# A mixture-of-experts kernel on 8 cores: the product of gates and down biases as one split product of 73 rows

## The chip, the cores and the metric

The kernel runs on the 8 cores of one Trainium2 chip, one program on all of them with different data. Each core has a matrix engine (PE), a vector engine (DVE), a scalar engine (ACT), a general engine (POOL) and a queue for transfers (SP), which run on their own and meet at semaphores. The metric is the time of the slowest core, in microseconds, lower is better.

## What is computed

The input is 2 x 2048 tokens of 256 features. The four layers are attention, a mixture of experts, a gated layer and the same mixture of experts again; each works on the normalised input and is added to it. All inputs are f32. The mixture of experts is the part around the change:

```python
scores = softmax(xt @ gate_w.T + gate_b)
top_w, top_i = top_k(scores, 2)
gate_dense = sum(one_hot(top_i, 8) * top_w[..., None], axis=1)
def expert(w1e, b1e, w3e, b3e, w2e, b2e):
    h = silu(xt @ w1e.T + b1e) * (xt @ w3e.T + b3e)
    return h @ w2e.T + b2e
y = einsum('etd,te->td', vmap(expert)(w1, b1, w3, b3, w2, b2), gate_dense)
z = (silu(xt @ ws1.T + bs1) * (xt @ ws3.T + bs3)) @ ws2.T + bs2
return y + z
```

The down biases b2 of the eight experts, each weighted with its gate, and bs2 with weight 1 add up to one small product for each token: 9 gates (the ninth is 1) by a 9x256 table.

## The kernel before

Each core owns 512 query tokens. Attention runs in 72 steps over blocks of 128 keys and four groups of heads. At a step, PE makes scores, ACT takes exponentials, POOL masks them, and PE multiplies them with values two steps later; between these, PE makes score products whose row maxima DVE takes (three PSUM banks in rotation). In steps set by a table, ACT and POOL also split the experts' weights in a high and a low part, since products run as three f32r products of parts (`three`).

The feed-forward part runs in four phases of ten units: phases 0 and 1 are the first mixture of experts for the two halves of 256 tokens, phases 2 and 3 the second. A unit `u` is one expert (units 8 and 9 of a phase are the shared expert's halves). For each, `up(u)` makes 24 products; ACT applies silu, DVE multiplies (`hf`), ACT rounds to the high part, DVE (phase 0) or POOL (later) subtracts for the low part (`hh`). PE runs `down(u)` two units later: two token tiles, six products each. DVE adds the result, weighted with the gate, to `x`. The gated layer (`gate_stage`) runs inside phases 1 and 2.

The order on each engine is the order of the code. Gates are computed by DVE (`route_next`), transposed by PE (`gates_t`, into the bank `misc`), copied by ACT (`gate_out`) to `gate_t`, and used in `down` of unit 8, where the bias product opens the accumulation:

```python
if e == EXP:
    pe.matmul(o, gate_t[ph % 2][:, ts], b2[:, :], start=True, stop=False)
```

Both operands are plain f32; `b2` holds 9 rows. The queue of SP loads the experts' weights one after the other, in the order of the code.

Of the kernel before, what the change touches and what calls it, by code (L numbers as in the profile page):

```python
# [6 lines left out]
P = 128  # L7
B, N, D = 2, 2048, 256
# [10 lines left out]
EXP = 8  # L19
NE = 10  # L20
NST = 16
DW = D + 2 * NST
GW = DW + EXP
EPS = 1e-5
NEG = -1e30

# [167 lines left out]
LN0_STD, LN0_TR, LN0_HIGH = LAST1 + 7, LAST1 + 11, LAST1 + 11  # L194

OUT_LOW_AT = LAST0 - 4


NPH = 4
# [22 lines left out]
def build(nc, xk_in, xq_in, krow_in, live_in, wqkv_in, uqkv_in, sqkv_in, wproj_in, uproj_in, sproj_in,  # L222
# [11 lines left out]
    with ctx:  # L234
        def sb(name, shape, dt=f32, stack=ctx):
            return stack.enter_context(nc.sbuf_tensor(name, shape, dt))

        def sem(name):
            return ctx.enter_context(nc.semaphore(name))
# [13 lines left out]
        b13 = sb("b13", [P, 2, NE * KC])  # L253
        gb = sb("gb", [P, HT, EXP])
        rev = sb("rev", [P, HT, EXP])
        gate = [sb(f"gate{i}", [P, HT, NE]) for i in range(2)]
        lg = sb("lg", [P, HT, EXP])
        lgt = sb("lgt", [EXP, HALF])
        sc = sb("sc", [P, HT, EXP])
# [57 lines left out]
        keys.close()  # L317
        for e in range(2, 7):
            expert_weights(e, ctx)
        b2 = sb("b2", [EXP + 1, D])  # L320
        bd = sb("bd", [P, DW])
        sb("keys_rest", [P, NPAIR * N - 5 * 6 * KC * D - D - DW])

# [8 lines left out]
        hh = [[sb(f"hh{i}{h}", [P, KC, HALF], f32r) for h in range(2)] for i in range(2)]  # L334
        xtf = [[sb(f"xtf{i}{h}", [P, KC, HALF], f32r) for h in range(2)] for i in range(2)]
        xnf = [sb(f"xnf{i}", [P, HT, D]) for i in range(2)]
        gate_t = [sb(f"gate_t{i}", [EXP + 1, HALF]) for i in range(2)]
        u1 = sb("u1", [P, HT, D])


# [40 lines left out]
        for e in (7, 8, 0, 1):  # L381
# [54 lines left out]
        s_dp, s_dz, s_dbc, s_dab, s_de, s_dl, s_dr, s_dx = (  # L436
            sem(n) for n in ("s_dp", "s_dz", "s_dbc", "s_dab", "s_de", "s_dl", "s_dr", "s_dx"))
        s_out = sem("s_out")

        block = ctx.enter_context(nc.Block())  # L440

# [23 lines left out]
        def _(sp):  # L465
# [106 lines left out]
            load_queries(2)  # L572
            load_expert(1)
            load_keys(3, slice(0, N), s_kg[3])
            sp.dma_start(b13[:, :, :], b13_in).then_inc(s_ffnc, 16)
            sp.dma_start(gb[:, :, :], gb_in[None, None, :].to_broadcast([P, HT, EXP])).then_inc(s_ffnc, 16)
            for g in range(NG - 1):
# [10 lines left out]

            sp.wait_ge(s_s2, NSTEP * 2)
            load_expert(6)  # L590
            sp.dma_start(b2[:, :], b2_in).then_inc(s_bias, 16)
            sp.dma_start(bd[:, :], bd_in[None, :].to_broadcast([P, DW])).then_inc(s_bias, 16)
            sp.wait_ge(s_pv, NSTEP)
            for e in range(7, NE):
# [9 lines left out]
        def _(pool):  # L604
# [73 lines left out]
            pool.memset(rden[:, :], 1.0).then_inc(s_pconst, 1)  # L678
            for e in range(EXP):
                pool.memset(rev[:, :, e], float(EXP - e)).then_inc(s_pconst, 1)  # L680
            for i in range(2):
                pool.memset(gate[i][:, :, EXP:NE], 1.0).then_inc(s_pconst, 1)


            pool.wait_ge(s_sig, 15)
# [43 lines left out]
        def _(act):  # L729
# [114 lines left out]
            for k in range(NSTEP):  # L844
                g, j, _, end = STEPS[k]
                w0, _ = step_cols(k)
                if k >= PRING:
                    act.wait_ge(s_pv, k - PRING + 1)
                if joined(k):
                    act.wait_ge(s_s2, 2 * k + 2)  # L850
                    both = ps2[j % 2][:, :, :].rearrange("p r (s c) -> p (r s) c", c=MINW)
                    act.activation(pr[k % PRING][:, :, w0:end], both[:, :, w0 - end + MINW:MINW],  # L852
                                   ACT.Exp, scale=exp_scale[:, 0:1]).then_inc(s_ex2, 2)
                else:
                    for r in range(2):
                        act.wait_ge(s_s2, 2 * k + r + 1)
                        act.activation(pr[k % PRING][:, 2 * r:2 * r + 2, w0:CH], ps2[r][:, :, w0:CH],  # L857
                                       ACT.Exp, scale=exp_scale[:, 0:1]).then_inc(s_ex2, 1)
                for i in SLOTS[k]:
                    if STREAM[i][1] == "turn":  # L860
                        transposed_max(i)
                if k in PREP:
                    piece_high(PREP[k])
                g, at = g - 1, k - g * KT
                if g >= 0 and at == (F_HIGH if g < NG - 2 else F_HIGH_NEXT):
                    act.wait_ge(s_am, g + 1)
                    act.activation(ah[g][:, :], rdb[:, :], ACT.Copy).then_inc(s_ah, 1)
                if k == HALF_HIGH_AT:
                    last_high(0)
                if k == LN0_HIGH:  # L870
                    split_high(NSEQ)
# [8 lines left out]

            def gate_out(a):
                act.wait_ge(s_gt, a + 1)
                act.activation(gate_t[a % 2][:, :], misc[0:EXP + 1, 0:HALF], ACT.Copy).then_inc(s_gts, 1)

            def softplus(c):

# [53 lines left out]
        def _(pe):  # L940
# [258 lines left out]
            def gates_t(a):  # L1199
                pe.wait_ge(s_gate, a + 1)  # L1200
                for t in range(HT):
                    mm = pe.transpose(misc[0:EXP + 1, t * P:(t + 1) * P], gate[a % 2][:, t, 0:EXP + 1], ident[:, :])
                mm.then_inc(s_gt, 1)

            def gate_stage(c):
# [29 lines left out]
            def down(u):  # L1235
                ph, e = divmod(u, NE)
                pe.wait_ge(s_hlo, u + 1)
                if u >= 2:
                    pe.wait_ge(s_acc, u - 1)
                if e == EXP:  # L1240
                    pe.wait_ge(s_gts, ph + 1)
                    pe.wait_ge(s_bias, 32)
                for t in range(HT):
                    ts = slice(t * P, (t + 1) * P)
                    o = py[u % 2][:, t * D:(t + 1) * D]
                    if e == EXP:
                        pe.matmul(o, gate_t[ph % 2][:, ts], b2[:, :], start=True, stop=False)
                    for kk in range(KC):
                        mm = three(o, hh[u % HRING][0][:, kk, ts], hh[u % HRING][1][:, kk, ts], whi[e][:, 2, kk, :], wlo[e][:, 2, kk, :],
                                   kk == 0 and e != EXP, kk == KC - 1)  # L1250
                mm.then_inc(s_y, 1)
# [44 lines left out]
        def _(dve):  # L1296
# [168 lines left out]
            for k in range(NSTEP):  # L1465
# [7 lines left out]
                if 0 <= g < NG - 2:  # L1473
                    if at == F_RECIP:
                        dve.wait_ge(s_dg, (g + 1) * HPG * 16)
                        dve.reciprocal(dsum[:, :], dsum[:, :]).then_inc(s_rd, 1)
                    if at == F_SPREAD:
                        dve.wait_ge(s_pconst, 1)
                        dve.wait_ge(s_rg, (g + 1) * HPG * 16)
                        spread(g, slice(0, CH), 0)  # L1480
                if k == OUT_LOW_AT:
                    dve.wait_ge(s_wph, 1)
                    dve.scalar_tensor_tensor(wpl[:, :, :], wp_raw[:, :, :], scl2[:, 1:2], wph[:, :, :].bitcast(f32),
                                             ALU.mult, ALU.subtract).then_inc(s_wpl, 1)
# [54 lines left out]
            def route_next(a):  # L1539
# [4 lines left out]
                if a >= 2:  # L1544

                    dve.wait_ge(s_gt, a - 1)
                    dve.wait_ge(s_acc, (a - 1) * NE)
                dve.tensor_tensor(gate[a % 2][:, :, 0:EXP], sc[:, :, :], eq[:, :, :], ALU.mult).then_inc(s_gate, 1)

            def add_expert(u):  # L1550
                ph, e = divmod(u, NE)
# [8 lines left out]

            def gate_inputs(c):
                dve.wait_ge(s_dp, c + 1)
                dve.wait_ge(s_bias, 32)
                for t in range(HT):
                    i = dve.tensor_tensor(zt[:, t, :], pd[t][:, 0:DW], bd[:, :], ALU.add)
                i.then_inc(s_dz, 1)
# [49 lines left out]
            dve.wait_ge(s_pconst, 1 + EXP + 2)  # L1616
            for u in range(NU):
                ph, e = divmod(u, NE)
                if ph == 0 and e == 4:
                    normalise(LN_OF_PH[1])  # L1620
                if ph in (1, 2):
# [117 lines left out]
```

## Time and profile before

| | |
|---|---|
| median of 3 runs | 407.55 us (406.04 to 407.83) |
| the profiled execution | 406.84 us |
| its span on the slowest core (core 1) | 404.9 us; the others 402.4 to 404.8 |
| PE, DVE, ACT, POOL busy | 93%, 65%, 55%, 37% of the span |

The span runs from the first to the last instruction of a core; the time of the execution is 1.9 us more. A busy PE is not a PE at its peak, since matmuls overlap; starts tell more than durations. The four phases take the time from about 222 us to the end.

### The profile page before, as it was taken

The numbers are of one execution on the slowest core, as the hardware profiler recorded it, in microseconds if no ns is written. First come the engines' busy times: TensorE is split into PE (matmuls) and PEld (weight loads), VectorE is DVE, ScalarE is ACT, GpSimd is POOL, SyncE is SP. The second block draws the span as 40 slices with busy tenths as digits, with TensorE's granted clock in tenths as the row PEclk, the third lists the DMA queues.
The fourth block names the chain that finished last, engine by engine and source line by source line (L and its number), as shares of the span: only waits on it lengthen the run. The fifth ranks groups of instructions, "written<-read, shape, count | busy, mean of one in ns | idle before, by whom it ended". The sixth has DMA issues, their size and how long they took to land.

```text
span 404.9 us, 7499 instructions; the slowest of 8 cores (402.4 to 404.9 us)
## 1 busy us (share of the span) xinstructions
PE 376.7 (93%) x2786; PEld 304.0 (75%) x2786; DVE 264.6 (65%) x654; ACT 223.4 (55%) x390; POOL 151.8 (37%) x216
## 2 busy tenths in 40 slices
PE   0679889999999999999999999999999999999996
PEld 0458778675555564555488999999999999999995
DVE  2377756788888988926337876576945688464433
ACT  1658534257777777768857753546354464443330
POOL 6465034044523543552157590131431414322331
PEclk9989989759999999999999999999999999999999
DMA  6866848269612002030073000000000000000000
GB/s 167 196 199 182 253 124 170 50 182 231 130 40 80 1 3 81 1 123 36 0 185 145 1 2 2 0 2 2 1 2 2 0 2 2 0 16 13 0 2 26
DMA packets 14167, 26.87 MB, mean 66 GB/s; under 512 B 3275, under 2 KB 7716, under 8 KB 13732
## 3 DMA queue, kind: packets, MB, share of 16 engines
q1 hardware_dynamic: 13522, 26.22, 24.2%
q8 instruction: 22, 0.36, 0.4%
q10 hardware_dynamic: 610, 0.18, 0.3%
q14 instruction: 13, 0.11, 0.1%
HBM read 18.99 MB, written 5.78 MB: 61 GB/s over the span
## 4 chain that ended last, share of the span: by engine, by line
PE 75%; DVE 13%; ACT 6%; issue 3%; DMA 2%; POOL 1%; DVEq 0%; ACTq 0%; POOLq 0%
PE bank L1062 9%; PE ps L943 9%; PE ps L944 8%; PE ps L945 8%; PE bank L1105 6%; PE bank L943 6%; PE ps L1082 5%; PE bank L945 5%; PE bank L944 5%; PE ps L1085 4%; DVE part L1403 3%; PE bank L1108 2%; PE ps L963 2%; DMA x<-xq_in 2%; DVE hf L1636 1%
## 5 line engine op out<-in xcount | busy, mean ns | idle before, releaser
L943 PE MATMUL ps<-xtf,whi 128*128 128x256 f32 x320 | 91.2, 285 | 1.4 <-DVE hf L1636 1.4
L944 PE MATMUL ps<-xtf,whi 128*128 128x256 f32 x320 | 90.5, 283 | 0.0
L945 PE MATMUL ps<-xtf,w_lo 128*128 128x256 f32 x320 | 90.5, 283 | 0.0
L726 POOL TENSOR_TENSOR hh<-hf,hh 128x512 fp32r<-128x512 f32 x30 | 39.4, 1314 | 107.7 <-ACT hh L919 107.7
L1062 PE MATMUL bank<-kp,qp 97*128 97x512 f32 x144 | 60.3, 455 | 3.2 <-DVE part L1403 1.8
L943 PEld LDWEIGHTS ps<-xtf,whi 128*128 128x128 f32 x320 | 61.3, 192 | 2.2 <-POOL w_lo L629 1.0
L944 PEld LDWEIGHTS ps<-xtf,whi 128*128 128x128 f32 x320 | 61.4, 192 | 0.0
L945 PEld LDWEIGHTS ps<-xtf,w_lo 128*128 128x128 f32 x320 | 61.4, 192 | 0.0
L919 ACT ACTIVATE hh<-hf 128x512 fp32r<-128x512 f32 x40 | 25.3, 632 | 63.2 <-DVE hf L1636 63.1
L1403 DVE TENSOR_REDUCE part<-bank 128x1 f32<-128x512 f32 x84 | 53.8, 685 | 8.8 <-PE bank L1062 8.6
L1636 DVE SCALAR_TENSOR_TENSOR hf<-ps,b,sil 128x256 f32<-128x256 f32 x80 | 35.0, 478 | 37.0 <-PE ps L945 23.9
L857 ACT ACTIVATE pr<-ps,exp_scale 128x1024 f32<-128x1024 f32 (+7 forms) x48 | 42.1, 925 | 17.0 <-PE ps L1085 16.8
L1558 DVE SCALAR_TENSOR_TENSOR x<-bank,gate,x 128x256 f32<-128x256 f32 x80 | 34.9, 478 | 20.8 <-PE bank L945 20.8
L629 POOL TENSOR_TENSOR w_lo<-w_raw,whi 128x256 fp32r<-128x256 f32 x60 | 45.5, 780 | 5.7 <-ACT whi L747 5.6
L909 ACT ACTIVATE sil<-ps,b 128x256 f32<-128x256 f32 x80 | 33.3, 468 | 24.1 <-PE ps L945 23.8
L943 PE MATMUL bank<-whi,hh 128*128 128x256 f32 x160 | 46.6, 292 | 0.0
L852 ACT ACTIVATE pr<-ps,exp_scale 128x1024 f32<-128x1024 f32 (+7 forms) x48 | 38.0, 802 | 14.9 <-PE ps L1082 14.1
L1062 PEld LDWEIGHTS bank<-kp,qp 97*128 97x128 f32 x144 | 28.2, 204 | 23.3 <-DVE part L1403 13.0
L944 PE MATMUL bank<-w_lo,hh 128*128 128x256 f32 x160 | 45.3, 283 | 0.0
L945 PE MATMUL bank<-whi,hh 128*128 128x256 f32 x160 | 45.2, 283 | 0.0
L693 POOL TENSOR_SCALAR_AFFINE_SELECT pr<-pr 128x128 f32<-128x128 f32 x64 | 20.9, 330 | 62.6 <-ACT pr L857 39.0
L1400 DVE CUSTOM_DVE_ANT_0 bank<-bank,mask_max 128x512 f32<-128x512 f32 x60 | 40.4, 713 | 4.6 <-PE bank L1062 4.1
(217 smaller groups left out, 698.7 us busy)
## 6 DMA issues: line engine op xcount, KB each, us to landing
w_raw<-wffn_in SPq DMA_DIRECT2D x10, 768.0 KB, 7.6
k_split<-kst SPq DMA_DIRECT2D x8, 512.0 KB, 4.1
kp<-k_split SPq DMA_DIRECT2D x6, 512.0 KB, 14.7
xs<-xk_in SPq DMA_DIRECT2D x4, 512.0 KB, 12.4
qp<-q_split SPq DMA_DIRECT2D x24, 64.0 KB, 3.9
kp<-kst SPq DMA_DIRECT2D x24, 64.0 KB, 2.1
kp<-k_split SPq DMA_DIRECT2D x3, 384.0 KB, 7.4
q_split<-kst SPq DMA_DIRECT2D x2, 512.0 KB, 3.3
```

Source lines behind the costliest of these rows:

```text
L629: pool.tensor_tensor(piece_of(wlo, wd_lo, piece), piece_of(wraw, wd_raw, piece), piece_of(whi, wd_hi, piece).bitcast(f32), ALU.subtract).t ...
L726: pool.tensor_tensor(hh[u % HRING][1][:, :, :], hf[u % 2][:, :, :], hh[u % HRING][0][:, :, :].bitcast(f32), ALU.subtract).then_inc(s_hlo, 1)
L852: act.activation(pr[k % PRING][:, :, w0:end], both[:, :, w0 - end + MINW:MINW], ACT.Exp, scale=exp_scale[:, 0:1]).then_inc(s_ex2, 2)
L857: act.activation(pr[k % PRING][:, 2 * r:2 * r + 2, w0:CH], ps2[r][:, :, w0:CH], ACT.Exp, scale=exp_scale[:, 0:1]).then_inc(s_ex2, 1)
L943: pe.matmul(out_ap, lh, rh, start=start, stop=False)
L944: pe.matmul(out_ap, lh, rl, start=False, stop=False)
L945: return pe.matmul(out_ap, ll, rh, start=False, stop=stop)
L1062: pe.matmul(psum[:, :], qp[g % RING][0:MROW, query_place(h), s * P:(s + 1) * P], kp[0:MROW, (HPG * g + h) // 2, c * CH:(c + 1) * CH], star ...
L1400: dve.tensor_tensor_reduce(out=ring[i % RING][:, :], in0=ring[i % RING][:, :], in1=mask_max[:, :], scale=1.0, scalar=-3e38, op0=ALU.add, o ...
L1403: dve.tensor_reduce(part[g % 2][:, h, s, c:c + 1], ring[i % RING][:, :], AX.X, ALU.max).then_inc(s_mx, 1)
L1558: i = dve.scalar_tensor_tensor(xs_, py[u % 2][:, t * D:(t + 1) * D], gate[ph % 2][:, t, e:e + 1], xs_, ALU.mult, ALU.add)
L1636: i = dve.scalar_tensor_tensor(hf[u % 2][:, k, :], ps2[u % 2][:, 1, k * HALF:(k + 1) * HALF], b13[:, 1, KC * e + k:KC * e + k + 1], sil[u ...
```

## The change

The table of biases and the gates are each split in a high part (rounded to f32r) and a low part. The parts stand side by side in three blocks of 32 rows: the table as high, low, high, and the gates as high, high, low. One f32r product over 73 rows (two blocks of 32 and 9 rows of the third, with zeros between) then is the sum of the three products of parts. It needs: the gates written three times (DVE, one instruction), a transpose of 73 columns, a copy of 73 rows (ACT), a subtraction on the last nine rows (DVE, `gates_low`), and, once, three transfers of the table, a rounding copy (ACT) and a subtraction (DVE) at attention step 28 (`B2_AT`), and cleared tiles (POOL).

```diff
+BPART = 32
+BROWS = 2 * BPART + EXP + 1
...
+B2_AT = KT + 12
...
             load_keys(3, slice(0, N), s_kg[3])
+            sp.wait_ge(s_b2z, 1)
+            for i in range(3):
+                sp.dma_start(b2_raw[i * BPART:i * BPART + EXP + 1, :], b2_in).then_inc(s_b2, 16)
...
             load_expert(6)
-            sp.dma_start(b2[:, :], b2_in).then_inc(s_bias, 16)
...
+            pool.memset(b2_raw[:, :], 0.0).then_inc(s_b2z, 1)
             for i in range(2):
-                pool.memset(gate[i][:, :, EXP:NE], 1.0).then_inc(s_pconst, 1)
+                pool.memset(gate[i][:, :, :], 0.0).then_inc(s_b2z, 1)
+                pool.wait_ge(s_b2z, i + 2)
+                pool.memset(gate[i][:, :, :].rearrange("p t (c w) -> p t c w", w=BPART)[:, :, :, EXP:NE], 1.0).then_inc(s_pconst, 1)
...
+                if k == B2_AT:
+                    act.wait_ge(s_b2, 3 * 16)
+                    act.activation(b2[:, :], b2_raw[:, :], ACT.Copy).then_inc(s_b2h, 1)
...
                 act.wait_ge(s_gt, a + 1)
-                act.activation(gate_t[a % 2][:, :], misc[0:EXP + 1, 0:HALF], ACT.Copy).then_inc(s_gts, 1)
+                act.activation(gate_t[a % 2][0:BROWS, :], misc[0:BROWS, 0:HALF], ACT.Copy).then_inc(s_gth, 1)
...
-                    mm = pe.transpose(misc[0:EXP + 1, t * P:(t + 1) * P], gate[a % 2][:, t, 0:EXP + 1], ident[:, :])
+                    mm = pe.transpose(misc[0:BROWS, t * P:(t + 1) * P], gate[a % 2][:, t, 0:BROWS], ident[:, :])
...
                     pe.wait_ge(s_gts, ph + 1)
-                    pe.wait_ge(s_bias, 32)
+                    pe.wait_ge(s_b2l, 1)
...
-                        pe.matmul(o, gate_t[ph % 2][:, ts], b2[:, :], start=True, stop=False)
+                        pe.matmul(o, gate_t[ph % 2][0:BROWS, ts], b2[0:BROWS, :], start=True, stop=False)
...
+                if k == B2_AT:
+                    dve.wait_ge(s_b2h, 1)
+                    low_rows = slice(BPART, BPART + EXP + 1)
+                    dve.tensor_tensor(b2[low_rows, :], b2_raw[low_rows, :], b2[low_rows, :].bitcast(f32), ALU.subtract).then_inc(s_b2l, 1)
...
+            def gates_low(a):
+                rows_ = slice(2 * BPART, BROWS)
+                dve.wait_ge(s_gth, a + 1)
+                dve.tensor_tensor(gate_t[a % 2][rows_, :], misc[rows_, 0:HALF], gate_t[a % 2][rows_, :].bitcast(f32), ALU.subtract).then_inc(s_gts, 1)
...
+                if e == GATES_AT[ph] + 1:
+                    gates_low(ph)
```

The order of instructions on PE stays as it was; its line numbers move, and the bias product is `L1261` in place of `L1247`. Two places on other engines get an instruction more. On ACT at attention step 28, with the exponentials of steps 27 to 30, the transposed maxima and their transfer, before the change:

```order
L852 ACTIVATE pr0<-ps2_1,exp_scale 128x4x160 [waits s_s2,s_pv]
L852 ACTIVATE pr1<-ps2_0,exp_scale 128x4x128 [waits s_s2,s_pv]
L831 ACTIVATE mneg_t<-bank5 16x128 [waits s_mt,s_m1]
L833 DMA qp2<-mneg_t 1x16x128 [waits s_mts]
L867 ACTIVATE ah0<-rdb 128x512 [waits s_am]
L852 ACTIVATE pr2<-ps2_1,exp_scale 128x4x96 [waits s_s2,s_pv]
L852 ACTIVATE pr0<-ps2_0,exp_scale 128x4x64 [waits s_s2,s_pv]
```

The same place on ACT after the change:

```order
L863 ACTIVATE pr0<-ps2_1,exp_scale 128x4x160 [waits s_s2,s_pv]
L863 ACTIVATE pr1<-ps2_0,exp_scale 128x4x128 [waits s_s2,s_pv]
L842 ACTIVATE mneg_t<-bank5 16x128 [waits s_mt,s_m1]
L844 DMA qp2<-mneg_t 1x16x128 [waits s_mts]
L877 ACTIVATE b2<-b2_raw 96x256 [waits s_b2]
L881 ACTIVATE ah0<-rdb 128x512 [waits s_am]
L863 ACTIVATE pr2<-ps2_1,exp_scale 128x4x96 [waits s_s2,s_pv]
L863 ACTIVATE pr0<-ps2_0,exp_scale 128x4x64 [waits s_s2,s_pv]
```

The rounding of the table stands behind the transfer of the maxima and ahead of the rounding of the outputs (`ah0`).

On DVE in phase 1, between unit 2 and unit 3, where `xtf01` is the low part of the input of the gated layer, after the change (before it, the row of `gate_t1` is not there):

```order
L1583 SCALAR_TENSOR_TENSOR x<-bank4,gate1,x 128x256 [waits s_acc,s_gate,s_y]
L1583 SCALAR_TENSOR_TENSOR x<-bank4,gate1,x 128x256
L1339 TENSOR_TENSOR xtf01<-bank7,xtf00 128x512 [waits s_xhi]
L1573 TENSOR_TENSOR gate_t1<-bank6,gate_t1 9x256 [waits s_gth]
L1663 SCALAR_TENSOR_TENSOR hf1<-ps2_1,b13,sil1 128x256 [waits s_hhi,s_hlo,s_silu,s_upb]
```

The subtraction comes right behind that low part and ahead of the gated product of unit 3. PE's gate stage waits for both.

## Rows read from the trace of the kernel before

**Rows 1.** The page: busy time by engine; busy tenths of the DMA engines, 40 slices.

```profile
PE 376.7 (93%) x2786; PEld 304.0 (75%) x2786; DVE 264.6 (65%) x654; ACT 223.4 (55%) x390; POOL 151.8 (37%) x216
...
DMA  6866848269612002030073000000000000000000
```

**Rows 2.** All waits of PE from 222 us on: total us, times, longest.

```profile
PE ps L943 <- DVE hf L1636: 0.5, 3, 0.2
PE bank L963 <- DVE xnf L1319: 0.2, 1, 0.2
```

**Rows 3.** PE in time order around the bias product: start, duration in us, line.

```profile
256.24 0.28 PE L944 MATMUL ps<-xtf,whi 128*128 128x256 f32 x1
256.36 0.28 PE L945 MATMUL ps<-xtf,w_lo 128*128 128x256 f32 x1
256.56 0.69 PE L1247 MATMUL bank<-b,gate_t 9*128 9x256 f32 x2
257.19 0.39 PE L943 MATMUL bank<-whi,hh 128*128 128x256 f32 x1
257.41 0.28 PE L944 MATMUL bank<-w_lo,hh 128*128 128x256 f32 x1
...
398.08 0.28 PE L945 MATMUL bank<-whi,hh 128*128 128x256 f32 x1
...
399.14 0.28 PE L944 MATMUL bank<-w_lo,hh 128*128 128x256 f32 x1
```

**Rows 4.** PE in time order where products of 97 rows meet those of 128.

```profile
37.65 0.28 PE L945 MATMUL ps<-wq_hi,xt 128*128 128x256 f32 x1
37.77 0.63 PE L1062 MATMUL bank<-kp,qp 97*128 97x512 f32 x2
38.24 0.39 PE L943 MATMUL bank<-xt,wq_hi 128*128 128x512 f32 x1
```

**Rows 5.** A low half on POOL, and the first matmul that reads it.

```profile
264.31 1.30 POOL L726 TENSOR_TENSOR hh<-hf,hh 128x512 fp32r<-128x512 f32 x1 [3.41 <-ACT hh L919]
...
273.31 0.28 PE L943 MATMUL bank<-whi,hh 128*128 128x256 f32 x1
```

**Rows 6.** Loads of weights for transposes, by shape: busy us, mean ns.

```profile
L963 PEld LDWEIGHTS bank<-ident,xnf 128*128 128x128 f32 x20 | 2.3, 140 | 0.5 <-DVE xnf L1319 0.5
...
L1202 PEld LDWEIGHTS bank<-ident,gate 128*9 128x9 f32 x8 | 0.7, 91 | 0.1
```

**Rows 7.** ACT, DVE and PE in time order around attention step 28.

```profile
140.88 0.41 ACT L747 ACTIVATE whi<-w_raw 128x256 fp32r<-128x256 f32 x1
...
143.54 0.53 ACTq L833 DMA_DIRECT2D qp<-mneg_t  x1
...
143.84 0.69 DVE L1403 TENSOR_REDUCE part<-bank 128x1 f32<-128x512 f32 x1 [0.25 <-PE bank L1062]
...
144.65 0.94 ACT L852 ACTIVATE pr<-ps,exp_scale 128x384 f32<-128x384 f32 x2
...
145.28 0.39 PE L1082 MATMUL ps<-qp,kp 98*128 98x256 f32 x1
```

**Rows 8.** DVE and PE in time order at the gate stage of phase 1.

```profile
270.43 0.69 DVE L1325 TENSOR_TENSOR xtf<-bank,xtf 128x512 fp32r<-128x512 f32 x1 [0.65 <-ACT xtf L739]
...
271.72 0.30 PE L943 MATMUL bank<-wd_hi,xtf 128*128 128x288 f32 x1
```

**Rows 9.** POOL in time order, from the clears to the first mask.

```profile
80.94 0.53 POOL L678 MEMSET rden<- 128x512 f32 x1
...
82.75 2.85 POOL L686 TENSOR_SCALAR wph<-wp_raw,scl 128x1024 fp32r<-128x1024 f32 x1 [0.95 <-DVE scl L1365]
86.53 0.32 POOL L693 TENSOR_SCALAR_AFFINE_SELECT pr<-pr 128x128 f32<-128x128 f32 x1 [0.92 <-ACT pr L857]
```

**Rows 10.** SP's issues in time order, after the keys of the last group.

```profile
91.72 0.43 SPq L576 DMA_DIRECT2D gb<-gb_in  x1
114.95 2.65 SPq L503 DMA_DIRECT2D qp<-q_split  x6
```

More of the change, by code:

```diff
@@ L255, in build @@
         rev = sb("rev", [P, HT, EXP])
-        gate = [sb(f"gate{i}", [P, HT, NE]) for i in range(2)]
+        gate = [sb(f"gate{i}", [P, HT, 3 * BPART]) for i in range(2)]
+        b2_raw = sb("b2_raw", [3 * BPART, D])
+        b2 = sb("b2", [3 * BPART, D], f32r)
         lg = sb("lg", [P, HT, EXP])
@@ L319, in build @@
             expert_weights(e, ctx)
-        b2 = sb("b2", [EXP + 1, D])
         bd = sb("bd", [P, DW])
-        sb("keys_rest", [P, NPAIR * N - 5 * 6 * KC * D - D - DW])
+        sb("keys_rest", [P, NPAIR * N - 5 * 6 * KC * D - DW])
         sig = ExitStack()
@@ L336, in build @@
         xnf = [sb(f"xnf{i}", [P, HT, D]) for i in range(2)]
-        gate_t = [sb(f"gate_t{i}", [EXP + 1, HALF]) for i in range(2)]
+        gate_t = [sb(f"gate_t{i}", [3 * BPART, HALF], f32r) for i in range(2)]
         u1 = sb("u1", [P, HT, D])
@@ L438, in build @@
         s_out = sem("s_out")
+        s_b2z, s_b2, s_b2h, s_b2l, s_gth = (sem(n) for n in ("s_b2z", "s_b2", "s_b2h", "s_b2l", "s_gth"))
         block = ctx.enter_context(nc.Block())
@@ L1547, in route_next @@
                     dve.wait_ge(s_acc, (a - 1) * NE)
-                dve.tensor_tensor(gate[a % 2][:, :, 0:EXP], sc[:, :, :], eq[:, :, :], ALU.mult).then_inc(s_gate, 1)
+                shape = [P, HT, 3, EXP]
+                dve.tensor_tensor(gate[a % 2][:, :, :].rearrange("p t (c w) -> p t c w", w=BPART)[:, :, :, 0:EXP],
+                                  sc[:, :, :].unsqueeze(2).to_broadcast(shape), eq[:, :, :].unsqueeze(2).to_broadcast(shape), ALU.mult).then_inc(s_gate, 1)
+            def gates_low(a):
+                rows_ = slice(2 * BPART, BROWS)
+                dve.wait_ge(s_gth, a + 1)
+                dve.tensor_tensor(gate_t[a % 2][rows_, :], misc[rows_, 0:HALF], gate_t[a % 2][rows_, :].bitcast(f32), ALU.subtract).then_inc(s_gts, 1)
             def add_expert(u):
@@ L1562, in gate_inputs @@
                 dve.wait_ge(s_dp, c + 1)
-                dve.wait_ge(s_bias, 32)
+                dve.wait_ge(s_bias, 16)
                 for t in range(HT):
```

## The prediction

> **What bounds the kernel now.** I read the page first, then the PE's waits, then the PE in order of time around the product that changes. The page has the PE busy for 93% of the span, far ahead of DVE, ACT and POOL [rows 1]. That figure alone proves little, because a pipelined PE can look busy while it is held up. So I looked at what it waited for from 222 us to the end, the stretch in which the four feed-forward phases run. It waited 0.7 us in all [rows 2]. In that stretch the other engines do not set the pace; an instruction that PE no longer issues there is time off the end, as long as nothing else becomes late.
>
> The product sits in that stretch eight times: four phases, two tiles of 128 tokens each. In order of time, the reader should look at the starts and not at the durations, which overlap. Two neighbouring matmuls of 256 columns start 0.12 us apart, as at 256.24 and 256.36. Around the bias product the starts are 256.36 (last of the matmuls before), 256.56 (the bias product, recorded as two passes), 257.19 (first matmul of the expert) and 257.41 (the second) [rows 3]. From the first to the last of these is 1.05 us. Without a bias product it would be two steps, 0.24. The product thus costs 0.81 us: 0.08 beyond a step to get in, 0.63 for two passes, 0.10 beyond a step to get out. The eight places give 0.81 or 0.82 each; the last runs from 398.08 to 399.14 [rows 3]. Eight of them are 6.5 us.
>
> **The change, part by part.**
>
> *PE, the product.* One matmul with both operands f32r, 73 rows deep and 256 columns wide, takes the place of the plain f32 one. No f32r product of 73 rows is in the trace. From below, it cannot be cheaper than the step of the other f32r products of 256 columns, 0.12. From above I let it keep both gaps and one of the two passes: 0.08 + 0.31 + 0.10 = 0.49. The nearest rows are the attention products of 97 rows, also f32r and also not the full 128: one starts 0.12 after a 128-row product of 256 columns, with no gap, and two of 512 columns hold the next 128-row product off by 0.47, or 0.235 each, twice the step of half the columns [rows 4]. So fewer rows open no gap, and the gaps of today go with the plain f32 operands. I take 0.12. Saving: 0.815 - 0.12 = 0.695 each, eight times **5.56 us**; by the upper bound 8 x 0.325 = 2.6.
>
> The Trainium skill has a rule against this on the page "TensorEngine Tiling (Array Packing)", section Key Properties: changing the tiling mode drains TensorE. If 73 rows counted as another mode than 128, a drain would stay on both sides; that is a rival below. The rows of 97 speak against it: no drain shows there.
>
> *Is the freed time used?* After a product, PE goes on to work of the next expert. It needs the low half of the hidden tile from POOL and the gated product from DVE. Those are early: POOL has the low half for one unit ready at 264.31 + 1.30 = 265.61, and the matmul that reads it starts at 273.31 [rows 5]. A phase that is 1.4 us shorter at its ninth expert does not use up 7.7 us. I count the saving in full.
>
> *PE, the transposes of the gates.* Eight of them load 73 columns of weights in place of 9. A load of 9 columns lasts 91 ns, one of 128 columns 140 [rows 6]. So each costs between 0 and 0.05 us, together 0 to 0.4; part of the load lies under the matmul before. I take **0.1**.
>
> *ACT at attention step 28.* The bias rows are rounded by one extra copy of 96x256. The nearest row is a copy of 128x256, 0.41 [rows 7]. It stands behind the transposed maxima and their DMA, and ahead of the rounding of the outputs and of the exponentials from 144.65. Queued behind it are therefore the exponentials of steps 29 and 30, and PE's scores at 145.28 follow the first of these with hardly any slack: that one would end some 0.6 after 144.65 [rows 7]. So PE slips here, by 0 (if a later wait gives it back) to 0.41. I take **0.2**.
>
> *DVE at the same step.* The low part (9x256) waits for that copy. ACT is done with issuing the DMA at about 144.1, the copy ends at about 144.5 and the low part at about 144.85, whereas DVE now takes its next maximum at 143.84 [rows 7]. That maximum is late by 1 us, but three PSUM banks are in rotation for the maxima, and DVE waits for PE ahead of it even now (0.25). I count nothing; if the rotation ran dry, the price would be up to 1.0.
>
> *DVE in the phases.* Four new subtractions of 9x256 read PSUM. One of 128x512 takes 0.69 [rows 8], so half the columns cost between 0.35 and 0.69; I take 0.45. They wait for ACT's copy of the gates, but so does the next thing in DVE's queue, since the sigmoid-weighted tile it needs comes behind that copy on ACT. In phases 1 and 2 there is a price to check: PE's gate stage overwrites the bank that the subtraction reads and now waits for it. The subtraction starts when the low part of the normalised input ends, 270.43 + 0.69 = 271.12, and ends near 271.57; the gate stage starts at 271.72 [rows 8]. It fits with 0.15 to spare. At the upper price it would be 0.1 late, in two phases. With the wider gate multiplication on DVE (48 elements in place of 16) I put **0.1** on this, 0 to 0.3.
>
> *POOL and SP.* POOL clears 96x256 and twice 128x192 and writes the ones behind waits. A clear of 128x512 takes 0.53, so these are some 0.3 + 0.4, and 0.3 for the waits: 1.0. POOL stands idle 0.95 ahead of the projection weights and 0.92 ahead of the first mask [rows 9]: nothing. Without that cover the first mask, and PE's first values, would be 1.0 late. SP issues three small transfers more, some 0.43 each, shortly ahead of the one at 91.72, behind which it issues nothing until 114.95 [rows 10]. One transfer of the same rows goes from behind the loads of the experts. Nothing waits for these.
>
> **Sum.** -5.56 + 0.1 + 0.2 + 0.1 = -5.16 us. The profiled execution took 406.84 us (span 404.9), so it would come to 401.7. It lies 0.7 below the median of the runs, 407.55, from which the same sum gives **402.4 us**, and that is my number.
>
> **The rivals.**
>
> 1. *The gaps stay.* PE stops on both sides of the 73-row product as it does today. With a pass of 0.12 the product costs 0.30, the saving is 8 x 0.515 = 4.1, net -3.7, 403.8; with 0.49, net -2.2, 405.3. For it: the gaps are there today. Against it: the entry to 97 rows is gap-free [rows 4].
>
> 2. *The saving is given back.* What follows the shorter products waits instead, so that PE stands where it did: 407.55 + 0.4 = 408 at worst, 406.5 if a quarter is kept. For it: a few waits on the gated product exist [rows 2]. Against it: 0.7 us of them in 183 us, and 7.7 us of lead [rows 5].
>
> 3. *Slower: step 28 waits for a transfer.* ACT now waits there for the bias rows to land. These are issued behind the weights of an expert and the keys of a group. If they landed after about 144, the exponentials would stand still, and PE with them; landing more than 5.2 us later, after 149, makes the kernel slower than before. At 152 it would be 410. For it: they share a queue with large loads. Against it: from the twelfth of the 40 slices to the wait, from about 111 us on, the DMA engines are busy two tenths or less [rows 1], which leaves them some 30 us.
>
> **How the numbers follow.** The forecast gets 0.76, the gaps that stay 0.12, the saving given back 0.08, the late transfer 0.04. The predicted time is that of the forecast alone. The low end, 401.0: all offsets at nothing give 402.0, and the runs of before reach 1.5 below their median, of which I allow 1.0. The high end, 404.4: the offsets at their upper bounds (0.4 + 0.4 + 0.3 = 1.1 in place of 0.4) give 403.1, and the milder half of rival 1 reaches 403.8, with the rest for the spread of the runs. What lies outside is the harder half of rival 1 and rivals 2 and 3, under 0.2. A measurement of this kernel can tell about 0.5% (2.0 us) from no change. Faster by more than that is under 405.5: the forecast and nearly all of rival 1, 0.87; within it 0.09; slower 0.04.
>
> **What the profile of the changed kernel would show.** The product once for each tile, eight records and not sixteen, its start 0.12 after the matmul before, and 0.12 to the matmul behind; four starts that now span 1.05 would span 0.36. PE's waits after 222 us still near 1 us. At step 28 the scores about 0.3 later than the rest of the stage explains; the gate stage starting with no wait for the subtraction. I am wrong if gaps show on both sides of the product, if PE's waits in the phases grow by several us, or if ACT waits for a transfer at step 28.

## The result and the profile after

The changed kernel took 401.88 us in the median of four runs (400.7 to 402.11), the kernel before 406.8 in the same job (405.68 to 407.83). The ratio is 0.9879, with a 95% interval from 0.9853 to 0.9904: 4.9 us less. Forecast were -5.16 and, counted from a median of 407.55, 402.4. The profiled execution took 400.7 us, with a span of 399.0.

For smaller differences than the runs can resolve I use two stretches, read on each core from the starts of its instructions: the **attention** (first exponential to first silu of ACT) and the **phases** (first silu to the start of DVE's last addition to x). The second repeats to 0.1 us on all eight cores. In four of the single runs further below (the routing, the bias rows at two places, 41 rows, the logits) cores 4 to 7 show a slightly lower clock and phases up to 0.7 us longer, so for these four the cores 0 to 3 count.

| stretch, us | before | after |
|---|---|---|
| phases | 188.8 to 188.9 | 184.0 |
| attention, on cores of its shorter / longer kind | 128.0 / 128.8 | 128.2 / 129.0 |

In both kernels the attention has one of two lengths, 0.8 apart, depending on the core (one core of the kernel before lies between, at 128.5). So the phases gave 4.85 and the attention took back 0.15 to 0.2 at either length: about -4.65 in the traces. The following rows are PE in order of time around the product, on core 7 of the changed kernel, at the first of the eight. The columns are start, duration, engine, line and operation.

```profile
255.28 0.28 PE L959 MATMUL ps<-xtf,w_lo 128*128 128x256 f32 x1
255.40 0.28 PE L1261 MATMUL bank<-b,gate_t 73*128 73x256 f32 x1
255.52 0.28 PE L957 MATMUL bank<-whi,hh 128*128 128x256 f32 x1
255.64 0.28 PE L958 MATMUL bank<-w_lo,hh 128*128 128x256 f32 x1
```

Read the starts: 0.12 to the product and 0.12 behind it, a span of 0.36 where [rows 3] have 1.05. The product costs one step, at the last of the eight too (392.74, 392.86, 392.98), and there are eight records of it, not sixteen. On the page PE has 2778 instructions in place of 2786, and DVE is busy 4.6 us more [rows 1]:

```profile
PE 369.4 (93%) x2778; PEld 300.1 (75%) x2778; DVE 269.2 (67%) x659; ACT 223.3 (56%) x391; POOL 152.0 (38%) x219
```

Eight products at -0.695 are -5.56, but the phases are only 4.85 shorter. PE's waits from 221 us on (in all, times, longest) show none of it; they stand as in [rows 2], and none of them lies between 260 and 270 us, where the first loss will be found:

```profile
PE ps L957 <- DVE hf L1663: 0.5, 3, 0.2
PE bank L977 <- DVE xnf L1333: 0.2, 1, 0.2
```

The starts of the first product of each phase do show it. Core 0 of the changed kernel has the rows below, and the fourth at 391.27: intervals of 48.06, 47.76 and 40.78.

```profile
254.67 0.28 PE L1261 MATMUL bank<-b,gate_t 73*128 73x256 f32 x1
302.73 0.28 PE L1261 MATMUL bank<-b,gate_t 73*128 73x256 f32 x1
350.49 0.28 PE L1261 MATMUL bank<-b,gate_t 73*128 73x256 f32 x1
```

Before they were 49.03, 49.02 and 42.14 on the same core. Each interval holds two products and should be shorter by 1.39. It is shorter by 0.97, 1.26 and 1.36: 0.42 and 0.13 are lost in the first two. What lies outside the three intervals, the stretch up to the first product and the one from the seventh to the end, holds the last two products and is shorter by 1.27 in place of 1.39: 0.1 is lost there.

**Where it is lost in phase 1.** First PE on core 7, where the transposes of the gated layer's input begin:

```profile
265.60 0.28 PE L959 MATMUL bank<-whi,hh 128*128 128x256 f32 x1
265.93 0.67 PE L977 MATMUL bank<-ident,xnf 128*128 128x128 f32 x4
266.44 0.38 PE L1216 MATMUL bank<-ident,gate 128*73 128x128 f32 x2
```

The step to L977 is 0.33 where its neighbours have 0.12, and the four transposes take 0.51. They read xnf, which DVE makes. DVE's rows up to it, same core:

```profile
256.93 0.88 DVE L1663 SCALAR_TENSOR_TENSOR hf<-ps,b,sil 128x256 f32<-128x256 f32 x2 [2.49 <-ACT sil L923]
...
258.89 0.97 DVE L1553 TENSOR_TENSOR sc<-sc,mx 128x16 f32<-128x16 f32 x1
...
261.94 0.87 DVE L1583 SCALAR_TENSOR_TENSOR x<-bank,gate,x 128x256 f32<-128x256 f32 x2
...
265.38 0.73 DVE L1333 TENSOR_SCALAR xnf<-x,mv,rstd 128x256 f32<-128x256 f32 x2
```

A row without brackets has no idle time ahead of it. From hf at 256.93 to xnf DVE now runs without a stop (from one short operation to the next it leaves 0.04 at most). In the kernel before, it stood idle three times in this chain, waiting for PE (two of them below, core 1; the third is 0.49 ahead of the second addition):

```profile
259.75 0.88 DVE L1558 SCALAR_TENSOR_TENSOR x<-bank,gate,x 128x256 f32<-128x256 f32 x2 [0.88 <-PE bank L945]
...
262.70 0.88 DVE L1636 SCALAR_TENSOR_TENSOR hf<-ps,b,sil 128x256 f32<-128x256 f32 x2 [0.34 <-PE ps L945]
```

PE came sooner, the slack of 1.71 us in DVE's chain was used up, and DVE became what PE waits for. One short operation, the multiplication of 128x16 at 258.89, also takes 0.97 where its successors take 0.17; POOL's subtraction of 128x512 runs from 258.55 to 259.84, and the two end together. In the kernel before, the same multiplication began just behind that subtraction and took 0.18. The Trainium skill lists, on the page "GPSIMD Engine Reference", section 1. Specifications, that the SBUF interfaces are shared with VectorE, with contention for instructions of two SBUF inputs. The traces agree: over all thirteen of this case and all cores, 1032 DVE operations with two inputs in SBUF and 128x16 results begin more than 0.3 us before the end of a POOL subtraction of 256 or 512 columns, and every one of them ends 0.03 to 0.04 after it. In the same position, reductions and reciprocals of one input take 0.17 at most (1112 of them) and additions with one input in PSUM 0.18 at most (133).

The stretched multiplication is what makes DVE late, by a sum over rows that no run isolates. By their starts, DVE's three stops cost 1.84, and xnf's first tile ended 0.16 earlier than PE needed: 2.00 of slack. The two shorter products use 1.39 of it, the multiplication 0.79 and the wider multiplication of the gates 0.03, together 2.21. PE's step is 0.21 longer. The products alone would have fitted.

**The gate stage.** Rows of DVE, then of PE, core 7, answering [rows 8]:

```profile
268.35 0.69 DVE L1339 TENSOR_TENSOR xtf<-bank,xtf 128x512 fp32r<-128x512 f32 x1 [0.67 <-ACT xtf L750]
269.07 0.42 DVE L1573 TENSOR_TENSOR gate_t<-bank,gate_t 9x256 fp32r<-9x256 f32 x1
```

```profile
269.41 0.28 PE L959 MATMUL ps<-xtf,w_lo 128*128 128x256 f32 x1
269.63 0.37 PE L957 MATMUL bank<-wd_hi,xtf 128*128 128x288 f32 x1
269.85 0.30 PE L958 MATMUL bank<-wd_lo,xtf 128*128 128x288 f32 x1
```

The gate stage (L957, 288 columns) overwrites the bank that L1573 reads until 269.49. It starts 0.22 after the matmul ahead of it, and its second matmul again 0.22 later in place of 0.13: 0.19 over the usual steps. In phase 2 the steps are 0.18 and 0.21, 0.14 over. Together 0.33. In both phases PE starts 0.15 after the end of the subtraction.

**The last unit.** The 0.1 outside the intervals is lost at the first matmul of the last unit, which needs POOL's low half. POOL and PE, first in the kernel before (core 1), then in the changed one (core 7):

```profile
397.05 1.28 POOL L726 TENSOR_TENSOR hh<-hf,hh 128x512 fp32r<-128x512 f32 x1 [3.02 <-ACT hh L919]
...
399.74 0.28 PE L943 MATMUL bank<-whi,hh 128*128 128x256 f32 x1
```

```profile
392.40 1.29 POOL L737 TENSOR_TENSOR hh<-hf,hh 128x512 fp32r<-128x512 f32 x1 [3.02 <-ACT hh L933]
...
393.74 0.39 PE L957 MATMUL bank<-whi,hh 128*128 128x256 f32 x1
```

POOL was 1.40 us early; the last two products, ahead of that matmul, used 1.39 of that, and PE now starts 0.05 after POOL's end. Its steps there are 0.16 and 0.22 in place of 0.12 each, 0.14 over, on every core. No run moves this wait; where the products cost 0.43 or 0.50 (experiments 1 and 2) POOL is 0.6 to 0.8 early and the steps are 0.12.

**Attention step 28.** ACT, DVE and PE on core 7, answering [rows 7]:

```profile
142.85 0.42 ACT L877 ACTIVATE b<-b_raw 96x256 fp32r<-96x256 f32 x1 [0.60 <-ACT mneg_t L842]
...
143.30 0.41 DVE L1498 TENSOR_TENSOR b<-b_raw,b 9x256 fp32r<-9x256 f32 x1 [0.98 <-ACT b L877]
...
144.30 0.39 PE L1096 MATMUL ps<-qp,kp 98*128 98x256 f32 x1 [0.23 <-ACT pr L863]
```

DVE stands 0.98 behind ACT's copy, and the scores at 144.30 wait for the exponentials behind it. The first mask of step 29 begins 2.28 us after that of step 27, on every core; before it was 1.98. These 0.3 are not made up in the step that follows (4.20 against 4.21).

**The transposes of the gates** cost nothing. Their loads are longer (144 ns against 91 in [rows 6]), but from the first of the two to the matmul behind them it is 0.14 as before.

### The profile page after: what moved, and what is told of

Same layout as the page of the kernel before. It is cut to its first block, busy times and chain, and to the rows that moved or that the text cites. A ratio compares the mean times of both kernels' runs of the same rounds, so it can differ in the third digit from the quotient of the medians.

```text
span 399.0 us, 7494 instructions; the slowest of 8 cores (397.1 to 399.0 us)
## 1 busy us (share of the span) xinstructions
PE 369.4 (93%) x2778; PEld 300.1 (75%) x2778; DVE 269.2 (67%) x659; ACT 223.3 (56%) x391; POOL 152.0 (38%) x219
## 4 chain that ended last, share of the span: by engine, by line
PE 71%; DVE 13%; ACT 6%; DMA 4%; issue 3%; SPq 1%; POOL 0%; ACTq 0%; DVEq 0%
PE ps L957 8%; PE ps L958 8%; PE ps L959 8%; PE bank L1076 8%; PE bank L1119 6%; PE bank L957 5%; PE ps L1096 5%; PE bank L959 5%; PE bank L958 5%; DMA xs<-xk_in 4%; PE ps L1099 4%; DVE part L1417 3%; PE bank L1122 2%; DVE hf L1663 1%; ACT pr L863 1%
## 5 line engine op out<-in xcount | busy, mean ns | idle before, releaser
L957 PE MATMUL ps<-xtf,whi 128*128 128x256 f32 x320 | 91.2, 285 | 1.4 <-DVE hf L1663 1.4
L958 PE MATMUL ps<-xtf,whi 128*128 128x256 f32 x320 | 90.5, 283 | 0.0
L957 PEld LDWEIGHTS ps<-xtf,whi 128*128 128x128 f32 x320 | 61.2, 191 | 2.1 <-POOL w_lo L637 1.0
L958 PEld LDWEIGHTS ps<-xtf,whi 128*128 128x128 f32 x320 | 61.2, 191 | 0.0
L957 PE MATMUL bank<-whi,hh 128*128 128x256 f32 x160 | 45.9, 287 | 0.0
L958 PE MATMUL bank<-w_lo,hh 128*128 128x256 f32 x160 | 45.3, 283 | 0.0
```

Of the source, the lines that this page charges most:

```text
L957: pe.matmul(out_ap, lh, rh, start=start, stop=False)
L958: pe.matmul(out_ap, lh, rl, start=False, stop=False)
```

## The experiments

Each kernel of the first six experiments ran once, and its time stands beside one run of before in the same job; the argument goes by steps and stretches.

**1. Is it the number form or the rows?** The change altered both: f32 to f32r, 9 rows to 73. Two kernels take them apart. The first keeps 73 rows and goes back to plain f32:

```diff
-pe.matmul(o, gate_t[ph % 2][0:BROWS, ts], b2[0:BROWS, :], start=True, stop=False)
+pe.matmul(o, gate_t[ph % 2][0:BROWS, ts].bitcast(f32), b2[0:BROWS, :].bitcast(f32), start=True, stop=False)
```

> The changed kernel, with the one product of 73 rows in plain f32 in place of f32r; all the work beside it stays. I read the stretch of the four phases, from the first silu to the last addition: 188.9 us before, 184.0 after. If the gaps and the second pass belong to the plain f32 operands (my theory), the product costs 0.81 again, in two records each, with gaps on both sides, and the stretch is 188.9 to 189.2: what lies above 188.9 is the price of the work beside the product. If they belong to the number of rows (9 rows are another shape of the array than 128, and 73 are not), the gaps of 0.08 and 0.10 are gone and only the two passes stay: 0.63 each, stretch about 187.6.

It took 403.36 us (before 406.7). PE around the product, core 0:

```profile
255.91 0.28 PE L959 MATMUL ps<-xtf,w_lo 128*128 128x256 f32 x1
256.03 0.60 PE L1261 MATMUL bank<-b,gate_t 73*128 73x256 f32 x2
256.28 0.47 PE L957 MATMUL bank<-whi,hh 128*128 128x256 f32 x1
256.58 0.28 PE L958 MATMUL bank<-w_lo,hh 128*128 128x256 f32 x1
```

There is no gap at the entry (0.12), two passes take 0.25, and the step out is 0.30. The cost is 0.67 - 0.24 = 0.43, and the phases take 186.0 to 186.1. My theory, that the gaps and the second pass both belong to plain f32, asked for 0.81 and fell. The other reading, no gaps and two passes at today's 0.63, was too high as well.

The second keeps f32r and uses the first 9 rows:

```diff
-pe.matmul(o, gate_t[ph % 2][0:BROWS, ts], b2[0:BROWS, :], start=True, stop=False)
+pe.matmul(o, gate_t[ph % 2][0:EXP + 1, ts], b2[0:EXP + 1, :], start=True, stop=False)
```

> The changed kernel, with the f32r product over the first 9 rows alone, high part by high part: it leaves out the products with the low parts. If the gaps belong to plain f32 (my theory), it costs one step, 0.12, as with 73 rows, and the stretch of the four phases stays at 184.0. If a change in the number of rows makes the engine drain, gaps of 0.08 and 0.10 come back beside it: 0.30 each, and the stretch is about 185.4.

403.15 us (before 406.7). PE around the product, core 2:

```profile
254.78 0.28 PE L959 MATMUL ps<-xtf,w_lo 128*128 128x256 f32 x1
254.99 0.38 PE L1261 MATMUL bank<-b,gate_t 9*128 9x256 f32 x1
255.29 0.39 PE L957 MATMUL bank<-whi,hh 128*128 128x256 f32 x1
255.52 0.28 PE L958 MATMUL bank<-w_lo,hh 128*128 128x256 f32 x1
```

Steps of 0.21, 0.30 and 0.23 where 0.12 each would be free: one pass, the same number form as its neighbours, and yet gaps on both sides. It costs 0.50, where my theory asked for 0.12 and its rival for 0.30; the phases take 186.5. With the two kernels known already, the cost of one product is

| us | 9 rows | 73 rows |
|---|---|---|
| plain f32 | 0.815 | 0.43 |
| f32r | 0.50 | 0.12 |

Going from 9 to 73 rows is worth 0.38, going from plain f32 to f32r 0.31, and the two simply add.

**2. How many rows are enough?** The first 41 rows, in f32r:

```diff
-pe.matmul(o, gate_t[ph % 2][0:BROWS, ts], b2[0:BROWS, :], start=True, stop=False)
+pe.matmul(o, gate_t[ph % 2][0:BPART + EXP + 1, ts], b2[0:BPART + EXP + 1, :], start=True, stop=False)
```

> The changed kernel, with the f32r product over the first 41 rows: it leaves out the product of the gates' low parts. 9 rows cost 0.50 and 73 rows 0.12. If only the shape of 9 rows makes PE drain, 41 rows cost 0.12 and the stretch of the phases stays at 184.0. If any product that covers half of the rows or less does, they cost 0.50 again and the stretch is 186.4.

403.72 us (before 407.13). PE around the product, core 0:

```profile
255.71 0.28 PE L959 MATMUL ps<-xtf,w_lo 128*128 128x256 f32 x1
255.92 0.38 PE L1261 MATMUL bank<-b,gate_t 41*128 41x256 f32 x1
256.23 0.38 PE L957 MATMUL bank<-whi,hh 128*128 128x256 f32 x1
```

The step out, to 256.45, is 0.22. So 41 rows cost what 9 cost, 0.50, and the phases take 186.5. Products of 9 and 41 rows pay at every switch between them and 128 rows, while 73 rows, and the 97 of [rows 4], do not; the limit lies somewhere between 41 and 73. The Trainium skill says, on the page "TensorEngine Tiling (Array Packing)", that the array is divided into tiles of 128, 64 or 32 rows (Available Configurations) and that changing the tiling mode drains TensorE (Key Properties). By that 9 and 41 rows fit a smaller tile and 73 do not; the rows agree at all four sizes.

**3. The gate stage.** In phases 1 and 2 the gates' low parts are subtracted ahead of the low half of the normalised input. The same matmuls are issued in the same order.

```diff
-                if e == GATES_AT[ph] + 1:
+                if ph in (0, 3) and e == GATES_AT[ph] + 1:
                     gates_low(ph)
...
                     if e == 2:
+                        gates_low(ph)
                         split_low(LN_OF_GATE[c])
```

> The changed kernel, with DVE's subtraction for the gates ahead of the low part of the normalised input in phases 1 and 2, where DVE sits idle 0.65 us waiting for ACT, in place of behind it. My theory: the gate stage of phase 1 starts 0.12 after the matmul before it in place of 0.22, with 0.13 and not 0.22 behind its first matmul; in phase 2 0.12 in place of 0.18; together 0.33 less, stretch of the phases 183.7. The rival, that the gate stage waits for the low part of the input itself, leaves these starts, or makes them later by up to 0.4, and the stretch at 184.0 to 184.4.

401.19 us (before 406.7); phases 183.7, as expected. The gate stage no longer waits: its start comes 0.12 after the matmul ahead of it, the next at 269.75. PE on core 0:

```profile
269.49 0.28 PE L959 MATMUL ps<-xtf,w_lo 128*128 128x256 f32 x1
269.61 0.30 PE L957 MATMUL bank<-wd_hi,xtf 128*128 128x288 f32 x1
```

**4. DVE's chain in phase 1.** The routing (the short operations of the chain above) goes ahead of the first expert's hidden tile, into the idle time of 2.49 us:

```diff
+                if ph > 0 and e == 0:
+                    route_top(ph)
...
                 if ph > 0:
-                    if e == 0:
-                        route_top(ph)
                     if e == 1:
```

> The changed kernel, with the first half of the routing of phases 1 to 3 (ten short DVE instructions) ahead of the gated product of the phase's first unit, where DVE sits idle 2.49 us waiting for ACT, in place of behind it. My theory for the 0.29 us that PE lost in phase 1 (0.21 before the transposes of the gated layer's input, 0.08 among them): with the shorter products DVE has no idle time left between the gated product at 256.93 and the normalised input at 265.38, so that DVE sets the start of these transposes; one of its ten short instructions also lasts 0.97 in place of 0.18 there, beside a long subtraction of POOL. Moved, the transposes start 0.12 after the matmul before, and the stretch of the phases is 183.7 in place of 184.0. The rival, that the wait comes from POOL's inverse deviation behind its own long subtraction, leaves 184.0.

400.41 us (before 407.13); phases 183.6 to 183.7 on cores 0 to 3, as expected. DVE on core 0 has its idle time back (another 0.56 stands ahead of the second addition), and the short multiplication its 0.17:

```profile
253.51 0.17 DVE L1553 TENSOR_TENSOR sc<-sc,mx 128x16 f32<-128x16 f32 x1
...
258.57 0.88 DVE L1665 SCALAR_TENSOR_TENSOR hf<-ps,b,sil 128x256 f32<-128x256 f32 x2 [1.49 <-PE ps L959]
```

PE's transposes start 0.12 after the matmul ahead of them. The edit gives back the idle time and the multiplication's 0.17 at once and does not separate the two. The gate stage still has its steps of 0.18 and 0.21: this is a second loss, separate from the one above.

**5. The bias rows at another step.** First, copy and subtraction both at step 17 (`B2_AT = KT + 12` becomes `KT + 1`).

> The changed kernel, with the rounding of the table of biases at attention step 17 in place of 28, where ACT waits 0.8 us for scores ahead of its exponentials. My theory: at step 28 the copy of 0.42 pushes the exponential of step 29 and, with it, PE's scores, and the masks of steps 27 and 29 stand 2.28 apart in place of 1.98; moved, they stand 1.98 apart again, and step 17 takes no more than 0.1 longer. The rival, that the 0.3 came from DVE's wait for the copy and would move with it, gives 0.3 or more at step 17. The phases stay at 184.0 either way.

401.17 us (before 406.7). Steps 27 to 29 are back at 1.98 to 2.00. But the mask of step 19 now stands 3.55 behind that of step 18, where the changed kernel has 3.32. My bound of 0.1 missed. ACT's copy fits there; DVE's subtraction does not. ACT, DVE and the loads of PE on core 3:

```profile
119.61 0.41 ACT L877 ACTIVATE b<-b_raw 96x256 fp32r<-96x256 f32 x1
...
121.28 0.41 DVE L1498 TENSOR_TENSOR b<-b_raw,b 9x256 fp32r<-9x256 f32 x1
...
122.13 0.19 PEld L1076 LDWEIGHTS bank<-kp,qp 97*128 97x128 f32 x1 [0.84 <-DVE part L1417]
```

DVE goes from maximum to maximum here, and PE waits for the banks; the subtraction pushes both back. So, second, the copy alone at step 17 (on ACT, `if k == B2_AT:` becomes `if k == KT + 1:`), with the subtraction left at 28.

> The changed kernel, with ACT's rounding of the table of biases at attention step 17 and DVE's subtraction left at step 28. At step 17 it was the subtraction on DVE that cost 0.2, not the copy; at step 28 it was the copy on ACT that cost 0.3. Apart, both lie in idle time: the masks of steps 27 and 29 stand 1.98 apart (2.28 in the changed kernel), those of steps 18 and 19 stand 3.32 apart (3.55 with both at 17). If the copy costs at step 17 as well, the latter is 3.5; if the subtraction costs at step 28, the former is 2.2.

402.89 us in one run (before 407.13), a time that says little by itself. The masks show what the edit did: 1.97 to 2.00 from step 27 to 29, 3.31 to 3.33 from 18 to 19. Neither cost is left. The attention took 127.9 on most cores, where the changed kernel has 128.2.

**6. The other small shape.** If 9 rows drain PE, so do the transposes of the logits, which have 8 rows. Two of them stand in a place (one record below). In the changed kernel, core 7, the starts of the four rows span 0.65; without the transposes they would span two steps, so these cost 0.41:

```profile
298.64 0.28 PE L959 MATMUL ps<-xtf,w_lo 128*128 128x256 f32 x1
298.85 0.28 PE L1210 MATMUL bank<-ident,lgt 8*128 8x8 f32 x2
299.07 0.38 PE L957 MATMUL bank<-whi,hh 128*128 128x256 f32 x1
299.29 0.28 PE L958 MATMUL bank<-w_lo,hh 128*128 128x256 f32 x1
```

The edit gives lgt 73 rows, cleared once, of which 8 are written; DVE's addition reads the wider layout. The transpose itself:

```diff
...
-mm = pe.transpose(misc[:, HALF + t * EXP:HALF + (t + 1) * EXP], lgt[:, t * P:(t + 1) * P], ident[0:EXP, 0:EXP])
+mm = pe.transpose(misc[:, HALF + t * P:HALF + t * P + BROWS], lgt[:, t * P:(t + 1) * P], ident[0:BROWS, 0:BROWS])
...
```

> The changed kernel, with the transposes of the logits over 73 rows (zeros below the 8) in place of 8. In the trace they stand 0.21 behind the matmul before, the next matmul 0.21 behind them and the one after it 0.22 later: 0.40 beyond the steps, with gaps like those of the 9-row product. If the rows make the gaps here too, the four places cost about 0.22 each, as the gates' transposes do, and the stretch of the phases is 183.3 to 183.6, less only where DVE's chain sets the pace; if not, it stays at 184.0.

401.54 us (before 407.13); phases 183.5 on cores 0 to 3. PE around them, core 0:

```profile
297.93 0.28 PE L962 MATMUL ps<-xtf,w_lo 128*128 128x256 f32 x1
298.05 0.29 PE L1213 MATMUL bank<-ident,lgt 73*128 73x73 f32 x2
298.15 0.36 PE L960 MATMUL bank<-whi,hh 128*128 128x256 f32 x1
298.35 0.28 PE L961 MATMUL bank<-w_lo,hh 128*128 128x256 f32 x1
```

Of the three wide steps one of 0.20 at the way out remains, and the cost is 0.42 - 0.24 = 0.18. Part of the gain is lost again in phase 1, where PE now waits for DVE's chain longer than before: its transposes there start 0.57 after the matmul ahead of them.

**7. All together**, five runs each (four with the logits), on the same chip against the same nine runs of before (406.49 us). First the gate stage, the routing and the copy at step 17, then these with the logits, then the change once more.

> The change with three edits together: the gates' low parts subtracted ahead of the low half of the normalised input (phases 1 and 2), the routing ahead of the hidden tile at the first expert of phases 1 to 3, and ACT's copy of the bias rows at step 17 while DVE's subtraction stays at step 28. Theory (three separate losses, each given back by its own edit): the stretch of the phases falls by 0.35 + 0.35, from 184.0 to 183.3, the masks of steps 27 and 29 stand 1.98 apart, and the time is 1.0 below that of the change in the same job, a ratio to before near 0.985. Rival (one chain on DVE is behind both phase losses, so that the two edits share their gain): 183.65, and 0.65 below the change.

> The three edits and the transposes of the logits over 73 rows too. Theory (a transpose of 8 rows has the same price of switching as a product of 9, and DVE, relieved by the routing's new place, does not take the gain back as it did alone): phases at 182.6 to 182.8, 0.5 to 0.7 below the kernel with three edits, 1.6 below the change. Rival (DVE sets the pace at the gated layer of phase 1 all the same): 183.1 or more.

> The changed kernel once more, on the same chip as the two above and against the same runs of the kernel before: phases 184.0, a ratio near 0.988, as measured.

| kernel | median, us | ratio to before, 95% | phases |
|---|---|---|---|
| the change again | 402.08 | 0.9892 [0.9875, 0.9909] | 184.0 to 184.1 |
| with three edits | 401.19 | 0.9869 [0.9852, 0.9886] | 183.4 |
| with the logits too | 400.01 | 0.9844 [0.9825, 0.9863] | 182.7 |

In the kernel with three edits the first products of the phases on core 0 start at

```profile
253.51 0.28 PE L1261 MATMUL bank<-b,gate_t 73*128 73x256 f32 x1
301.13 0.28 PE L1261 MATMUL bank<-b,gate_t 73*128 73x256 f32 x1
348.75 0.28 PE L1261 MATMUL bank<-b,gate_t 73*128 73x256 f32 x1
```

and at 389.52. The intervals are 47.62, 47.62 and 40.77, shorter than before by 1.41, 1.40 and 1.37. The saving of 1.39 per interval is there in full, so in these intervals the two losses of phases 1 and 2 are all there is. The phases, 183.4, lie 0.1 above the expected 183.3, and 0.25 below the rival in which the two edits share their gain. Eight products alone would make them 188.85 - 5.56 = 183.3; the 0.1 that is left over is the wait of the last unit, whose steps are still 0.16 and 0.22. The time lies 0.9 below that of the change (1.0 expected). With the logits the phases fall by another 0.7, as expected, where alone they gave 0.5. The intervals of the runs overlap for the change and the three edits, and they separate the change from the kernel with all of it, the fastest measured here: 1.6% below before.

## Why the prediction came out, step by step

| step | predicted | measured | shown by |
|---|---|---|---|
| eight products | -5.56 | -5.56 | starts around L1261 |
| freed time counted in full | 0 | +0.29 and +0.14 | phase 1, experiment 4; the last unit's steps |
| gate stage waits | +0.1 (0 to 0.3) | +0.33 | steps of L957, L958; experiment 3 |
| gate transposes | +0.1 | 0 | steps unchanged |
| copy at step 28 | +0.2 | +0.2 to +0.3 | masks; experiment 5 |
| sum | -5.16 | -4.65 in the traces | -4.92 in the runs (interval -3.9 to -6.0) |

**The product.** The number was right, the reason was not. The step that failed is "fewer rows open no gap, and the gaps of today go with the plain f32 operands". A 9-row product in f32r has gaps on both sides, and a 73-row product in plain f32 has none at its entry. The products of 97 rows in [rows 4] tell of 97 rows; I took them for any number below 128. That 73 rows lie on the side of 97 and not of 41 was luck: nothing in the prediction asked for it, and with 41 rows the same reasoning would have given 0.12 where 0.50 was measured. The larger part of the gain, 0.38 of 0.695, comes from rows that were added, most of them zeros, and the smaller, 0.31, from f32r: one pass less (0.12) and a gap of 0.18 at the way out.

**Rival 1** had the rule right and the place wrong. Switching between shapes does hold PE up, for 9 and 41 rows; 73 rows count with 128. Its price was right too: with 41 rows the product cost 0.50, where the rival's upper end had 0.49, and the phases gave 2.35 in place of 4.85.

**"Is the freed time used?"** failed in the step "I count the saving in full". It looked at one supplier, POOL's low half, at one unit, with a lead of 7.7 us [rows 5]. At the last unit that lead was 1.40, and the last two products used it up. The supplier that came late in phase 1 is DVE, with the normalised input: 1.39 from the two shorter products and 0.8 from the one multiplication that grew were more than its slack. What PE's waits in [rows 2] say is what is late already (their row for xnf, 0.2 us once, is of phase 0), not how much slack is left; for that, one counts DVE's idle time behind PE. Rival 2, the saving given back, came true in this small part.

**The gate stage** was found ahead of time, with the right cause; the size was off. The step that failed is "it fits with 0.15 to spare", which counts no time from DVE's end to PE's start. The traces show 0.15 for it, wherever the subtraction holds PE. The subtraction took 0.42 (0.45 assumed), so that the 0.60 between the low half's end and the gate stage [rows 8] were just enough; but PE had gained 0.10 on that low half, and the second matmul came late too. At 0.33 by the steps it lies just beyond the upper bound. (Over the eight cores, the two intervals give 0.32 for experiment 3 and the phases 0.31.)

**Step 28** behaved as written: DVE waited 0.98 for the copy, its late maximum cost nothing that the masks show, and the scores came 0.3 later. **Rival 3** did not appear: ACT's copy begins 0.60 after its own last piece of work, ahead of it stands the issue of the transposed maxima, and no row has it wait for the bias rows. POOL's clears used 0.89 of the 0.95 us for which it stood idle ahead of the projection weights, and no row waits for SP's three transfers.

With the same terms the other kernels can be worked out. Without any loss the phases take 183.3. Eight products that cost 0.31 more make 185.8, eight that cost 0.38 more 186.3. In these slower kernels two of the losses vanish: the transposes start 0.12 after the matmul ahead of them, and so does the last unit. The gate stage keeps its steps of 0.17 and 0.21 in both phases, 0.26 in all, which makes 186.0 and 186.6 (73 rows in plain f32: 186.0 to 186.1; 9 rows in f32r: 186.5).

## What to carry to other kernels

Where a matmul of few rows stands among full ones, look at the starts on both sides of it; if gaps show there, compare it with rows padded by zeros before anything else, since its multiplications are not what it costs. When PE becomes faster, count for each thing it reads how long the engine that makes it stood idle waiting for PE: that is the slack, and a view of what PE waits for does not show it. Count it at every place, the last one too: 7.7 us at one unit were 1.40 at another. And a row that supports a rule must share the property that the rule is about; a row of 97 says nothing on 9.

## What the runs showed of the hardware

- A product of 9 or 41 rows and 256 columns between products of 128 rows costs 0.50 us, one of 73 rows 0.12 (f32r), with gaps on both sides of the small ones (0.21, 0.30, 0.23 for three steps of 0.12).
- Plain f32 adds 0.31 to it at 9 as at 73 rows: a second pass, and at 73 rows a step of 0.30 to the f32r product behind it.
- Two transposes of 8 rows cost 0.41 between products of 128 rows, and over 73 rows 0.18.
- A DVE multiplication of 128x16 took 0.97 us in place of 0.17 while POOL subtracted a tile of 128x512. In all 1032 cases in the traces a DVE operation of that size with two inputs in SBUF, once begun under such a subtraction with over 0.3 us of it left, ended 0.03 to 0.04 after it.
- A matmul that is held by DVE's subtraction for the gates starts 0.15 us after its end, one that is held by POOL's low half at the last unit 0.05.
